# Second attention of a two-layer kernel: other key transfers, seven slots of row maxima ahead, another order of the tail

## The edit

Keys: `khi` and `klo` hold each key once, without the second copy multiplied by 0 or 1 (`hpar`, which goes). `ks` is set to zero once by GpSimd during the feed-forward layer, and the transfers write only the halves that are not zero: six transfers of 16 partitions for all 256 keys, where there were six of 32 partitions for 128 keys each. `qhi`, `qlo` and `qs` have the tile of 128 tokens as an outer dimension, so that a query transfer moves runs of 256 numbers, where it moved runs of 128.

Order: two of the query projections stand behind the first two slots of row maxima; `AHEAD` is 7; a product whose result is not read follows each product of row maxima in slots 2 to 6; the six products before the row maxima go, and ten before the first transpose become thirteen, with three more behind it. `max_rows` stands behind the transposed scores of its slot, `spread_norm` behind slot 3. In the tail `g_output(0, 0)` leaves slot 14 and `g_attend(1, 0, 1)` comes into it; the outputs of tile 0 stand among the last products with the values; `x3_transpose(0)`, `linear(0)` and VectorE's `normalise` of tile 0 stand behind the output of tile 1, and `linear` is issued in two parts. `x3Th` and `x3Tl` are doubled.

```diff
@@ -65,7 +65,8 @@
 SLOTS = NT * PAIRS * UNIT
-AHEAD = 8
+AHEAD = 7
+SPREAD_SLOT = 3
 
@@ -224,12 +224,12 @@
     x2T = sb(gqa, "x2T", [P, KT, S])
-    khi = sb(gqa, "khi", [P, 2, S], F32R)
-    klo = sb(gqa, "klo", [P, 2, S], F32R)
-    qhi = sb(gqa, "qhi", [P, G, S], F32R)
-    qlo = sb(gqa, "qlo", [P, G, S], F32R)
+    khi = sb(gqa, "khi", [P, S], F32R)
+    klo = sb(gqa, "klo", [P, S], F32R)
+    qhi = sb(gqa, "qhi", [P, NT, G, P], F32R)
+    qlo = sb(gqa, "qlo", [P, NT, G, P], F32R)
     v32 = sb(gqa, "v32", [P, 2, KVH, 32])
-    qs = sb(gqa, "qs", [P, PAIRS, UNIT, 2, S], F32R)
+    qs = sb(gqa, "qs", [P, PAIRS, NT, UNIT, 2, P], F32R)
     gmax = [sb(gqa, f"gmax{i}", [P, 2, UNIT, 2]) for i in range(2)]
@@ -240,8 +240,8 @@
     yTl = [sb(gqa, f"yTl{i}", [P, KT, P], F32R) for i in range(NT)]
-    x3Th = sb(gqa, "x3Th", [P, KT, P], F32R)
-    x3Tl = sb(gqa, "x3Tl", [P, KT, P], F32R)
+    x3Th = [sb(gqa, "x3Th", [P, KT, P], F32R), qhi[:, 0]]
+    x3Tl = [sb(gqa, "x3Tl", [P, KT, P], F32R), qhi[:, 1]]
     woh = sb(gqa, "woh", [P, KT, D], F32R)
@@ -733,10 +733,10 @@
         def row_maxima(i):
-            unit, p2, rows, pair = unit_of(i)
+            unit, p2, t, pair = unit_of(i)
             if i == 0:
-                for t in range(NT):
-                    pe.wait_ge(sem(f"ks{t}"), 48)
+                pe.wait_ge(sem("ks"), 96)
+                pe.wait_ge(sem("ks_zero"), 1)
                 pe.wait_ge(sem("ccol"), 1)
@@ -745,8 +745,11 @@
                     pe.wait_ge(sem("gmax"), n - len(GS) + 1)
-                pe.matmul(PS[:, GS[n % len(GS)], :], qs[0:96, pair, p2, a_, rows],
+                pe.matmul(PS[:, GS[n % len(GS)], :], qs[0:96, pair, t, p2, a_, :],
                           ks[0:96, p2, :, :].rearrange("p a n -> p (a n)"), start=True, stop=True).then_inc(sem("gs"), 1)
+                if 2 <= i < AHEAD:
+                    pe.wait_ge(sem("v32"), 1)
+                    tensor_occupy(1, PS[:, GT[1], :], ks[0:96, 0, 0, 0:P], ks[0:96, 0, :, :].rearrange("p a n -> p (a n)"))
 
@@ -771,7 +774,7 @@
                     m = pe.matmul(PS[:, GT[blk], a_ * S:(a_ + 1) * S], ks[0:100, p2, a_, blk * P:(blk + 1) * P],
-                                  qs[0:100, pair, p2, :, rows], start=True, stop=True)
+                                  qs[0:100, pair, t, p2, :, :], start=True, stop=True)
                 m.then_inc(sem("gst"), 1)
@@ -843,18 +846,18 @@
 
-        def linear(t):
+        def linear(t, part):
             bank = PS[:, linear_bank(t), :]
-            if t == 0:
+            if t == 0 and part == 0:
                 pe.wait_ge(sem("linear_w"), 3 * KT)
                 pe.wait_ge(sem("gqa_added"), 1)
-            for part in range(2):
-                pe.wait_ge(sem("x3T"), 2 * t + part + 1)
-                for k in range(2 * part, 2 * part + 2):
-                    pe.matmul(bank, x3Th[:, k, :], Wfh[:, k, :], start=(k == 0), stop=False)
-                    pe.matmul(bank, x3Th[:, k, :], Wfl[:, k, :], start=False, stop=False)
-                    m = pe.matmul(bank, x3Tl[:, k, :], Wfh[:, k, :], start=False, stop=(k == KT - 1))
-            m.then_inc(sem("lin"), 1)
+            pe.wait_ge(sem("x3T"), 2 * t + part + 1)
+            for k in range(2 * part, 2 * part + 2):
+                pe.matmul(bank, x3Th[t][:, k, :], Wfh[:, k, :], start=(k == 0), stop=False)
+                pe.matmul(bank, x3Th[t][:, k, :], Wfl[:, k, :], start=False, stop=False)
+                m = pe.matmul(bank, x3Tl[t][:, k, :], Wfh[:, k, :], start=False, stop=(k == KT - 1))
+            if part == 1:
+                m.then_inc(sem("lin"), 1)
 
@@ -862,8 +865,9 @@
         pe.wait_ge(sem("whole_sum"), 2 * FM)
-        tensor_occupy(10, PS[:, KB, :], inth[:, 0, 0:P], Wdh[:, 0, :])
+        tensor_occupy(13, PS[:, KB, :], inth[:, 0, 0:P], Wdh[:, 0, :])
         x2_transpose(0)
+        tensor_occupy(3, PS[:, KB, :], inth[:, 0, 0:P], Wdh[:, 0, :])
         project_k(0)
@@ -872,25 +876,25 @@
         project_q(0, 3)
-        for g in range(G):
-            project_q(1, g)
+        project_q(1, 0)
+        project_q(1, 1)
         project_v(0)
         project_v(1)
-        pe.wait_ge(sem("klo"), 2 * NT)
-        tensor_occupy(3, PS[:, KB, S:2 * S], wq[:, 0, 0:P], x2T[:, 0, :])
         for i in range(AHEAD):
             row_maxima(i)
-            if i == UNIT:
+            if i < 2:
+                project_q(1, 2 + i)
+            if i == UNIT - 1:
                 max_rows(0)
-            if i == UNIT + 2:
-                spread_norm()
         for i in range(SLOTS):
...
                 row_maxima(n)
-            if n > UNIT and n <= SLOTS and n % UNIT == 0:
-                max_rows(n // UNIT - 1)
             transposed_scores(i)
+            if n >= 2 * UNIT - 1 and n < SLOTS and n % UNIT == UNIT - 1:
+                max_rows(n // UNIT)
+            if i == SPREAD_SLOT:
+                spread_norm()
             if SLOTS // NT <= i < SLOTS // NT + 4:
@@ -901,22 +905,24 @@
             if i == 14:
-                g_output(0, 0)
                 g_attend(1, 0, 0)
-        g_output(0, 1)
-        g_attend(1, 0, 1)
+                g_attend(1, 0, 1)
+        g_output(0, 0)
         g_attend(1, 1, 0)
...
         g_normalise(1, 0)
-        x3_transpose(0)
+        g_output(0, 1)
         g_normalise(1, 1)
...
         g_output(1, 1)
-        linear(0)
+        x3_transpose(0)
+        linear(0, 0)
         x3_transpose(1)
-        linear(1)
+        linear(0, 1)
+        linear(1, 0)
+        linear(1, 1)
 
@@ -1116,7 +1122,8 @@
         def key_ones():
-            act.wait_ge(sem("tables2"), 32)
+            act.wait_ge(sem("tables2"), 16)
+            act.wait_ge(sem("ks_zero"), 1)
             act.activation(ks[96:100], kones[96:100].unsqueeze(1).broadcast_to([4, UNIT, 2, S]),
@@ -1147,8 +1154,7 @@
             act.wait_ge(sem("k_ps"), t + 1)
-            for a_ in range(2):
-                act.activation(khi[:, a_, cols], PS[:, KB, cols], ACT.Copy, scale=hpar[:, a_:a_ + 1]).then_inc(sem("khi"), 1)
+            act.activation(khi[:, cols], PS[:, KB, cols], ACT.Copy).then_inc(sem("khi"), 1)
 
@@ -1208,11 +1214,12 @@
         def x3_hi(t):
-            if t >= 1:
-                act.wait_ge(sem("lin"), t)
+            if t == 1:
+                act.wait_ge(sem("qs3"), 48)
+                act.wait_ge(sem("qs1"), 48)
             for part in range(2):
                 act.wait_ge(sem("x3T_ps"), 2 * t + part + 1 if t else 2)
-                act.activation(x3Th[:, 2 * part:2 * part + 2, :], x3_half_bank(t, part), ACT.Copy).then_inc(sem("x3Th"), 1)
+                act.activation(x3Th[t][:, 2 * part:2 * part + 2, :], x3_half_bank(t, part), ACT.Copy).then_inc(sem("x3Th"), 1)
 
@@ -1227,17 +1234,20 @@
         q_parts(0, 3)
-        for g in range(G):
-            q_parts(1, g)
+        q_parts(1, 0)
+        q_parts(1, 1)
         v_parts()
+        q_parts(1, 2)
+        q_parts(1, 3)
         max_rows(0)
         output_weights_hi()
-        norm_spread()
         for i in range(SLOTS):
             n = i + AHEAD
-            if n > UNIT and n <= SLOTS and n % UNIT == 0:
-                max_rows(n // UNIT - 1)
             exps(i)
+            if n >= 2 * UNIT - 1 and n < SLOTS and n % UNIT == UNIT - 1:
+                max_rows(n // UNIT)
+            if i == SPREAD_SLOT:
+                norm_spread()
             if i == 10:
@@ -1570,21 +1580,19 @@
             cols = slice(t * P, (t + 1) * P)
-            dve.wait_ge(sem("khi"), 2 * t + 2)
-            for a_ in range(2):
-                dve.scalar_tensor_tensor(klo[:, a_, cols], PS[:, KB, cols], hpar[:, a_:a_ + 1], khi[:, a_, cols].bitcast(F32),
-                                         ALU.mult, ALU.subtract).then_inc(sem("klo"), 1)
+            dve.wait_ge(sem("khi"), t + 1)
+            dve.tensor_tensor(klo[:, cols], PS[:, KB, cols], khi[:, cols].bitcast(F32), ALU.subtract).then_inc(sem("klo"), 1)
 
...
             dve.wait_ge(sem("qhi"), G * t + g + 1)
-            dve.scalar_tensor_tensor(qlo[:, g, cols], PS[:, QBANKS[g], cols], float(HD ** -0.5), qhi[:, g, cols].bitcast(F32),
+            dve.scalar_tensor_tensor(qlo[:, t, g, :], PS[:, QBANKS[g], cols], float(HD ** -0.5), qhi[:, t, g, :].bitcast(F32),
                                      ALU.mult, ALU.subtract).then_inc(sem("qlo"), 1)
...
         def row_maximum(i, a_):
-            unit, p2, rows, pair = unit_of(i)
+            unit, p2, t, pair = unit_of(i)
             if unit >= 2 and p2 == 0 and a_ == 0:
@@ -1655,31 +1663,34 @@
         q_parts(0, 3)
-        for g in range(G):
-            q_parts(1, g)
+        q_parts(1, 0)
+        q_parts(1, 1)
         for i in range(AHEAD):
...
             row_maximum(i, 1)
+            if i < 2:
+                q_parts(1, 2 + i)
         for n in range(AHEAD, SLOTS + 1):
...
                 row_maximum(n, 0)
-                row_maximum(n, 1)
             if n > UNIT and n % UNIT == 0:
                 max_rows(n // UNIT - 1)
+            if n < SLOTS:
```

(55 more changed lines are left out.)

## What the kernel has to compute

```python
x = _layernorm(x + _L0_attn_ref(x, ...))
x = _layernorm(x + _L0_ffn_ref(x, ...))
x = _layernorm(x + _L1_attn_ref(x, Wq, Wk, Wv, Wo, bo))
x = _layernorm(x + _L1_ffn_ref(x, W, lora_A, lora_B, magnitude))

def _L1_attn_ref(x, Wq, Wk, Wv, Wo, bo):      # 32 query heads, 8 key heads, d = 16
    q = (x @ Wq.T).reshape(b, t, h_kv, g, d).transpose(0, 2, 3, 1, 4)
    k = (x @ Wk.T).reshape(b, t, h_kv, d).transpose(0, 2, 1, 3)
    v = (x @ Wv.T).reshape(b, t, h_kv, d).transpose(0, 2, 1, 3)
    att = jnp.einsum('bhgqd,bhkd->bhgqk', q, k) / scale
    att = jax.nn.softmax(att, axis=-1)
    y = jnp.einsum('bhgqk,bhkd->bhgqd', att, v)
    return y.transpose(0, 3, 1, 2, 4).reshape(b, t, e) @ Wo.T + bo

def _L1_ffn_ref(x, W, lora_A, lora_B, magnitude):
    base = jnp.einsum('bsi,oi->bso', x, W)
    lora = jnp.einsum('bsr,or->bso', jnp.einsum('bsi,ri->bsr', x, lora_A), lora_B)
    column_norm = jnp.sqrt(jnp.sum((W + lora_B @ lora_A) ** 2, axis=1))
    return (base + lora) / column_norm * magnitude
```

## Baseline

| | us |
|---|---|
| time before, median of 3 runs | 320.17 (319.57 to 321.16) |
| time of the profiled execution | 318.49 |
| its span (slowest core, core 3) | 316.9 |
| TensorE busy in the span | 271.3 (86%) |
| VectorE busy | 200.8 (63%) |
| ScalarE busy | 163.7 (52%) |
| GpSimd busy | 130.8 (41%) |

### Its profile

The page is one execution under the profiler, slowest core; times in us unless marked ns, Lnnn a source line. Parts: engine busy times, 40 slices in busy tenths (PEclk is TensorE's granted clock), DMA queues, the critical chain, the costliest instruction groups (busy, mean ns, idle before and its releaser), DMA issues.

```text
span 316.9 us, 4847 instructions; the slowest of 8 cores (308.9 to 316.9 us)
## 1 busy us (share of the span) xinstructions
PE 271.3 (86%) x1617; PEld 202.9 (64%) x1617; DVE 200.8 (63%) x529; ACT 163.7 (52%) x406; POOL 130.8 (41%) x118
## 2 busy tenths in 40 slices
PE   0688998677879999998998888998887999999983
PEld 0577898664848778685674565465666965645462
DVE  0202569975559999998692348865766348933564
ACT  1012343766677575654746317787782313787320
POOL 0000021867394554625414016676774305980001
PEclk9997997985999999999999999999998996999998
DMA  5999999992715695954910005910000593000001
GB/s 157 275 204 300 186 303 328 272 309 53 257 23 167 189 238 139 309 83 171 267 69 0 2 0 154 305 59 0 2 0 0 118 147 38 5 4 0 2 0 66
DMA packets 27428, 41.21 MB, mean 130 GB/s; under 512 B 3621, under 2 KB 14918, under 8 KB 27276
## 3 DMA queue, kind: packets, MB, share of 16 engines
q1 hardware_dynamic: 27404, 40.91, 47.1%
HBM read 37.92 MB, written 0.56 MB: 121 GB/s over the span
## 4 chain that ended last, share of the span: by engine, by line
PE 44%; DVE 22%; ACT 13%; issue 8%; POOL 5%; SPq 4%; DMA 3%; DVEq 0%; POOLq 0%; ACTq 0%
PE PS L512 4%; DVE gmax L1592 4%; ACT prob L1027 3%; DMA nib_par<-in_nib_par 3%; PE PS L788 2%; PE PS L720 2%; PE PS L395 2%; PE PS L468 2%; PE PS L458 2%; PE PS L525 2%; PE PS L422 2%; PE PS L773 2%; PE PS L540 2%; DVE prob L1436 2%; DVE acc L1352 2%
## 5 line engine op out<-in xcount | busy, mean ns | idle before, releaser
L1744 POOL TENSOR_TENSOR prob<-prob,rsum 128x512 f32<-128x512 f32 (+1 forms) x16 | 25.5, 1596 | 32.6 <-DVE rsum L1443 32.2
L1027 ACT ACTIVATE prob<-prob,nmax 128x128 f32<-128x128 f32 (+1 forms) x64 | 28.3, 444 | 14.2 <-DVE nmax L1436 14.2
L512 PE MATMUL PS<-kT,qT 128*128 128x128 f32 (+1 forms) x128 | 26.2, 351 | 1.8 <-POOL qT L1735 1.3
L512 PEld LDWEIGHTS PS<-kT,qT 128*128 128x128 f32 x128 | 20.6, 203 | 10.9 <-issue 8.7
L1735 POOL TENSOR_TENSOR qT<-r 64x512 f32<-64x512 f32 x16 | 20.4, 1275 | 13.7 <-DVE r L1424 12.5
L648 PE MATMUL PS<-x1h,ints 128*128 128x256 f16 x88 | 20.8, 275 | 5.1 <-ACT half L1090 2.5
L1035 ACT ACTIVATE pT<-PS 128x512 f32<-128x512 f32 (+1 forms) x16 | 12.9, 809 | 21.7 <-PE PS L525 21.7
L1592 DVE TENSOR_REDUCE gmax<-PS 128x2 f32<-128x512 f32 x32 | 19.7, 681 | 4.3 <-PE PS L748 4.2
L1700 POOL TENSOR_TENSOR rstd<-stat,minus_half 128x1 f32<-128x1 f32 x8 | 4.4, 552 | 41.8 <-DVE stat L1326 41.7
L649 PE MATMUL PS<-x1l,ints 128*128 128x256 f16 x88 | 20.6, 273 | 0.0
L1777 POOL TENSOR_TENSOR Wdl<-wtmp,Wdh 128x512 fp32r<-128x512 f32 x11 | 14.1, 1280 | 14.2 <-ACT Wdh L1079 14.2
(11 more groups left out here) (211 smaller groups left out, 790.1 us busy)
## 6 DMA issues: line engine op xcount, KB each, us to landing
wt_o<-in_o_w SPq DMA_DIRECT2D x8, 1024.0 KB, 9.8
zrep<-zeros SPq DMA_DIRECT2D x11, 384.0 KB, 8.5
ints<-in_qpack SPq DMA_DIRECT2D x11, 384.0 KB, 9.8
wq_i<-in_wq_i SPq DMA_DIRECT2D x4, 1024.0 KB, 11.1
wt_qn<-in_qnT SPq DMA_DIRECT2D x8, 512.0 KB, 8.2
wt_pe<-in_q_pe_w SPq DMA_DIRECT2D x8, 256.0 KB, 12.7
gsc<-in_gsc SPq DMA_DIRECT2D x1, 1408.0 KB, 11.8
wt_k<-in_wkT SPq DMA_DIRECT2D x8, 128.0 KB, 8.9
```

The source lines that it names most:

```text
L512: m = pe.matmul(bank[:, h, 0:nk], qT[c % 3][:, h, j * P:(j + 1) * P], keys, start=True, stop=True)
L1027: ins = act.activation(p, p, ACT.Exp, bias=nmax[i % 3][:, h:h + 1], scale=-1.0, accum_out=psum_[i % 3][:, h:h + 1])
L1744: pool.tensor_tensor(p, p, rsum[i % 3][:].unsqueeze(2).broadcast_to([P, HC, nk]), ALU.mult).then_inc(sem("prob"), 1)
```

## A guess before measuring

TensorE's order and the transfers were taken to bound the stage before the row maxima, then VectorE's reductions, then TensorE; the transfers become the limit. Terms of -5 + 3 = -2 us gave 318.0 us, range 315.0 to 320.8.

## On the chip

Change in run time: +2.5%.

The change made the kernel slower: 328.69 us in the median (327.03 to 332.57, 4 runs) against 320.39 us before, a ratio of 1.0247 with a 95% interval of 1.0200 to 1.0293.

What follows compares the result with a forecast made beforehand.

Steps and rivals of the forecast that it cites:

- The tail gives back 3 us: Tail: tile 0's norm ahead of tile 1's second division, about 1 us; linear layer and its addition, about 2 us more.
- The first reduction comes 3.5 us earlier: Start of the row maxima: with transfers as the limit, the first reduction was put at 255, not 258.5 us.
- the first key projection: Before the row maxima: added products fill TensorE's gap, taking back 1 us; the first projection had taken 2.03 us.
- the nine issues: Transfers before the row maxima: nine issues of 0.61 us each, from about 246.9 us.
- The landing: Transfers before the first reduction: an estimated 2 us to land after the issues.
- The reductions then run at 0.61 us each: Row maxima: VectorE does 32 reductions of about 0.61 us; the maxima's rows should then come just in time.
- Two query projections were counted as taken off the path: Path to the row maxima: two query projections, 0.9 us each, leave it, along with six filler products, 1.3 us.
- So the last scores end 5 us earlier: End of the transposed scores: the last ones end about 5 us earlier than 294.1 us.
- The first transposed scores: After the first row maxima: no longer behind the second unit's maxima or norm's spread, expected at 265, not 270.3 us.
- The strongest way to the slower side: Front and tail: late transfers or stalled units leave a 1.5 us front gain, and the tail's 3.5 us make 322 us.

## Looking back

### Why the prediction was wrong

A gain of 2 us was forecast, as 5 us won up to the last transposed scores less 3 us lost in the tail, the stretch behind them. Measured were 8.3 us lost between the medians. **The main cause is the tail's new order, with the lower clock that its waits brought**: from the last transposed scores on, the cores took 25.5 us in the median (up to 27.2 us) instead of 20.4 us, and with the old order of the tail on TensorE and VectorE put back alone the time was only 1.0067 times that of before, instead of 1.0247 times. Against the forecast the larger error lies ahead of the tail: 5 us were to be won there and about 2 us were lost, while the tail lost 5.1 us where 3 us were forecast.

- *The tail gives back 3 us: the mechanism was right, and a term was left out.* VectorE's norm of tile 0 ahead of tile 1's division, and the linear layer of tile 0 no longer in the shade of tile 1's norm, cost 3.5 us at full clock: 23.9 us instead of 20.4 us on all eight cores once products without a reader filled the two longest waits. TensorE's waits for VectorE in the tail grew from 1.7 us to 5.1 us. What the sum lacked is what a wait does to the products behind it. After TensorE had been idle for 2.1 us, most of the next nine products took 0.43 us each instead of 0.23 us (granted clock 0.50, which is 1.2 GHz) on six of the eight cores, and on two of these again behind the next wait. That cost 1.6 us in the median and 3.3 us on the slowest cores; the fillers alone brought the time from 1.0247 to 1.0148 times that of before. The Trainium skill's page "TensorE: Matmul & The Clock Gate" (section "What's actually happening") has the clock follow how busy the engine has recently been, 1.2 GHz idle and 2.4 GHz busy; the tail with its waits filled, at 0.98 to 1.00 on every core, agrees.
- *The first reduction comes 3.5 us earlier: it came 0.8 us earlier.* The start itself was right: the first key projection fell from 2.03 to 1.13 us, and the nine issues took 6.0 us and started where expected. The landing was estimated at 2 us and took 3.2 us, and on seven cores the clock fell to 0.50 at the products behind that wait. In a kernel with the new transfers and every order of before nothing came earlier at all (16.9 us into the stage against 16.8 us), since TensorE's own projections and products without a reader end at the same point.
- *The reductions then run at 0.61 us each: this step failed.* They took 25.0 us from first to last instead of 21.0 us. Two query projections were counted as taken off the path; they were moved behind the first two slots of row maxima, where VectorE waits for what TensorE does next, and the first of them took 1.71 us at half clock. The shorter lead (seven slots of maxima ahead of the scores, where it was eight) added a stop at every unit of four slots, where TensorE held the next product back until the last reduction of the unit was done; VectorE waited 0.5 to 0.9 us each time. Seven cores went through this at half clock for a part of it; on the one core whose clock stayed at 1.00 from the first reduction to the last transposed scores, the reductions took 22.8 us, and that whole stretch 36.8 us, against 39.0 us in the median of the cores and 36.1 us before. The mean clock of the stretch was not lower than before (0.92 on the slowest core, 0.91 on most cores before), which suggests, without showing it, that the place where the clock falls counts. With the old tail, putting the two projections back ahead of the maxima gave 1.0002 times the time of before; putting back the lead of eight instead, with the old places of the rows of maxima and of the norm's spread, gave 1.0041 times.
- *So the last scores end 5 us earlier: they ended about 2 us later in the stage* (16.0 us to the first reduction and 39.0 us from there, instead of 16.8 and 36.1 us). The first transposed scores were 1.4 us earlier (27.1 us into the stage instead of 28.5 us), and the slower maxima took that back within a few slots.
- *The strongest way to the slower side* was named in the prediction as late transfers, stalls at the units and a tail of 3.5 us, 322 us in all. All three occurred. The price was too low by the clock and by the moved projections.

What stays open: how the front's loss divides between the moved projections and the shorter lead, since each put back takes most of it and their intervals overlap. The new transfers alone, with every order as before, gained nothing or cost up to 0.8% (ratio 1.0000 to 1.0078); there the stretch of the row maxima and scores ran at a granted clock of 0.86 on all eight cores, where seven of eight had about 0.9 before, and took 37.2 us instead of 36.1 us. Why the clock stayed low for longer is not shown.

### What to carry to other kernels

A product that leaves the path to one event is not free where it lands: look which engine waits for what stands behind it. When an order is changed near the end of a kernel, list for each engine what now stands ahead of the work that the last tile needs; two pieces of VectorE's work on the wrong tile cost 1.7 us here before the clock was counted. Price a new wait of TensorE as the wait plus the slower products behind it, at the lower level's time from the trace, and where the wait can't be avoided, fill it: 17 products without a reader won back about 3 us.

### What was not expected of the hardware

Cores with the same instructions in one execution did not get the same clock. In the kernel after, core 6 waited 2.68 us for the query transfers and kept a granted clock of 1.00 from the first reduction to the last transposed scores, while the other seven fell to 0.50 behind waits of 2.59 to 3.00 us. That stretch took 36.8 us on core 6, and 39.0 and 39.1 us on cores 0 and 5. Behind a wait of 2.1 us in the tail, the same on all eight cores, six fell and two did not. As the slowest core counts, such a wait is paid although some cores escape.

Halving the number of packets did not raise the rate of the transfers inside the core. In the stretch where they were bound, the queries moved at about 150 GB/s, in runs of 512 bytes before and of 1,024 bytes after, with the DMA engines' share above 1.0 in both (1.07 to 1.28). A key transfer of half the bytes landed sooner; the list of issues in the kernel after (operation, count, KB each, median us from issue to landing):

```profile
qs<-qhi SPq DMA_DIRECT2D x8, 128.0 KB, 3.7
qs<-qlo SPq DMA_DIRECT2D x4, 128.0 KB, 3.9
ks<-khi SPq DMA_DIRECT2D x4, 64.0 KB, 2.5
```

Before, the keys (128 KB each) took 4.0 to 4.5 us and the queries 5.4 to 6.0 us. The Trainium skill's page "DMA: Bandwidth & Descriptors" (section "Anatomy of one DMA — SWDGE (gpsimd) path") fits a transfer that GpSimd issues as about 2.0 us plus its bytes at 436 GB/s, by which 64 KB would take an estimated 2.2 us and 128 KB 2.3 us. The transfers here are issued by SyncE: the keys come near that estimate (2.5 us), the queries, queued behind one another, do not (3.7 to 3.9 us), and the measurement decides.
